# DVE's program begins with the first image's statistics and moments; work on constants stands behind them

## The chip, the cores and the metric

One core of a Trainium2 chip runs the whole kernel in one launch. The metric is device microseconds (us) of one execution; the figure quoted for a kernel is the median of several runs.

## The reference

32 images of 256 channels and 64 x 64 positions go through one layer: a normalization over the channels, a gate computed from the image's mean that picks the larger of two affine maps for each channel, then a normalization of each position (a token), a router that chooses 2047 of 4096 tokens, and a feed-forward network for those.

```python
x = x + _L0_conv_ref(_ln_c(x), L0_conv_w1, L0_conv_b1, L0_conv_w2, L0_conv_b2)
t = _to_tokens(x)
t = t + _L0_ffn_ref(_ln_t(t), L0_ffn_attention_mask, L0_ffn_wr, L0_ffn_br, L0_ffn_w1, L0_ffn_b1, L0_ffn_w2, L0_ffn_b2)
...
def _ln_c(v, eps=1e-6):
    m = jnp.mean(v, axis=1, keepdims=True)
    s = jnp.var(v, axis=1, keepdims=True)
    return (v - m) / jnp.sqrt(s + eps)
...
weights = (jnp.einsum('bsd,do->bso', x, wr) + br)[..., 0]
_, idx = jax.lax.top_k(weights, k)
sel_idx = idx[:, :kk]
h = jax.nn.gelu(jnp.einsum('bkd,dh->bkh', sel, w1) + b1)
y = jnp.einsum('bkh,hd->bkd', h, w2) + b2
y = y * w_sel[..., None]
```

## The kernel before

The tokens of an image lie in a tile T (128 partitions, 32 blocks of 256 channels; three such tiles take turns). An image passes through stages that are spread over four periods, so that while one image is in the feed-forward network the next three are in earlier stages. Each engine's order of stages within a period is a table of numbers (AT); the engines keep step by semaphores alone. The first four periods are a ramp in which only the first images are in flight; a period with all stages runs for the images after that.

The stages that matter here, for the first image: SP loads T in eight chunks of 512 KB (s_xt0 to s_xt7). DVE takes 32 statistics, one for each block (stage N1, `bn_stats`), then the moments and three Newton steps for 1/sqrt (stage N1M: `moments`, `newton`), and signals s_mom. ACT normalizes T in 32 activations (stage NORM); PE sums the normalized rows; then the gate (SUM, SE1 to SE4) goes between PE, DVE and ACT; then the stages CV and N2 make the second input, TK and RANK choose tokens, POOL scatters the chosen rows to a table in HBM, and the feed-forward network begins.

What stands ahead of the stages:

- SP issues, in this order on its one queue, the eight chunks of image 0, fifteen small loads of constants (s_const), and the two weight matrices of 1 MB each (s_wload). Then it waits for s_const, issues six writes of one row each into the tables in HBM (s_zrow), and waits for those. Then come its stages: chunks of image 1, of which the first waits for s_stat0 (DVE's 32 statistics), between chunks of X, the first image in channel order.
- ACT begins with a wait for s_const and s_zrow; then NORM waits for s_mom. The table load that ACT's first activation needs stands between.
- PE begins with a product of a ones matrix and the router's weights (rws, L470). It waits for s_const and for s_wsplit, and signals s_rws; the ones matrix lies in the third tile T, where `ones_sq`, `tri_f` and the raw weights have a staging area.
- DVE begins with six memsets. Then it waits for s_const, makes three small tiles from constants (L757 to L759, which signal s_wsplit), waits for s_rws and takes the product out of PSUM (L761). Then come its stages; behind stage N1M of the first image stands `split_weights`, which waits for s_wload and splits the weights in four instructions (L765 to L768). SP's loads of the third image wait for the end of that (s_wsplit at 2).

`link` makes DVE wait for its own instruction before the next that reads the result (s_chain).

Of the kernel before, what the change touches and what calls it, by code (L numbers as in the profile page):

```python
# [5 lines left out]
ALU = mybir.AluOpType  # L6
# [9 lines left out]
DMA = 16  # L16
# [82 lines left out]
def metaformer_kernel(nc, x, x_tokens, conv_w1, conv_b1, conv_w2, conv_b2, router_w, router_b, ffn_w1, ffn_b1,  # L99
# [27 lines left out]
    with ctx:  # L127
        def sb(name, shape, dt):
            return ctx.enter_context(nc.sbuf_tensor(name, shape, dt))

        def sem(name):
            return ctx.enter_context(nc.semaphore(name))
# [17 lines left out]
        tri = sb("tri", [P, P], BF16)  # L150
# [9 lines left out]
        rw = sb("rw", [P, HALVES], F32)  # L160
        rb = sb("rb", [P, 1], F32)
        rw_sum = sb("rw_sum", [P, 1], F32)
        rw_c = sb("rw_c", [P, HALVES, 32], F32)
# [39 lines left out]
        y_ps, h_ps, aux_ps = psum[0:2], psum[2:4], psum[4:4 + AUX]  # L203
# [6 lines left out]
        s_const = sem("s_const")  # L210
# [4 lines left out]
        s_wsplit = sem("s_wsplit")  # L215
        s_rws = sem("s_rws")
# [132 lines left out]
        ones_sq = stage_area[:, 6 * H:6 * H + P]  # L349
        tri_f = stage_area[:, 6 * H + P:6 * H + 2 * P]  # L350
# [115 lines left out]
        def _(pe):  # L466
            pe.wait_ge(s_const, DMA * 15)
            pe.wait_ge(s_wsplit, 1)
            for h in range(HALVES):
                rws = nc.tensor.matmul(aux_ps[0][:, 0:1], ones_sq, rw[:, h:h + 1],  # L470
                                       start=(h == 0), stop=(h == HALVES - 1))
            rws.then_inc(s_rws, 1)

# [264 lines left out]
        def _(dve):  # L738
# [3 lines left out]
            def mark(ins):  # L742
                chain["here"] += 1
                ins.then_inc(s_chain, 1)
                return chain["before"] + chain["here"]

            def link(ins):
                dve.wait_ge(s_chain, mark(ins))
# [4 lines left out]
            nc.vector.memset(ones_c[:, 0:1], 1.0)  # L753
            nc.vector.memset(ones_row[:], 1.0)
            nc.vector.memset(ones_b[:], 1.0).then_inc(s_zero, 1)
            dve.wait_ge(s_const, DMA * 15)
            nc.vector.memset(rw_c[:, :, 1:32], 0.0)  # L757
            nc.vector.tensor_copy(rw_c[:, :, 0], rw[:])
            nc.vector.tensor_copy(tri[:], tri_f).then_inc(s_wsplit, 1)  # L759
            dve.wait_ge(s_rws, 1)  # L760
            link(nc.vector.tensor_scalar(rw_sum[:], aux_ps[0][:, 0:1], -1.0, None, ALU.mult))  # L761

            def split_weights():
                dve.wait_ge(s_wload, 2 * DMA)
                nc.vector.tensor_copy(w1_hi[:], w1_raw)  # L765
                link(nc.vector.tensor_copy(w2_hi[:], w2_raw))
                nc.vector.tensor_tensor(w1_lo[:], w1_raw, w1_hi[:].bitcast(F32), ALU.subtract)
                link(nc.vector.tensor_tensor(w2_lo[:], w2_raw, w2_hi[:].bitcast(F32), ALU.subtract))  # L768
                dve.sem_inc(s_wsplit, 1)
# [205 lines left out]
            def low_half(b, q, s):  # L975

                dve.wait_ge(s_ghi, STEPS * b + s + 1)
                if s >= LO_RING:
                    dve.wait_ge(s_mm2, products(b, s - LO_RING))
                elif later(b, 1):  # L980
                    dve.wait_ge(s_mm2, products(b - 1, STEPS + s - LO_RING))
                nc.vector.tensor_tensor(g_lo[place(q, s, LO_RING)][:], g[place(q, s, G_RING)][:],  # L982
                                        g_hi[s % HI_RING][:].bitcast(F32), ALU.subtract).then_inc(s_glo, 1)

            def period(p):
                if p.full:
                    chain.setdefault("first", chain["before"] + chain["here"])
                    chain["before"] = chain["first"] + chain.get("each", 0) * (p.b - FIRST_FULL)
                    chain["here"] = 0
                elif p.b == FIRST_FULL + N_FULL:  # L990
                    chain["before"], chain["here"] = chain["first"] + chain["each"] * N_FULL, 0
                for s in range(STEPS):
                    for job in p.jobs("DVE", 2 * s):
                        stage(p, job)
                        if job == ("N1M", AHEAD, 1) and p.offsets == (AHEAD,):
                            split_weights()
                    if s == 0 and -1 in p.offsets:
                        low_half(*p.image(-1), STEPS - 1)
                    if s > 0 and 0 in p.offsets:
                        low_half(*p.image(0), s - 1)  # L1000
                    for job in p.jobs("DVE", 2 * s + 1):
                        stage(p, job)
                if p.full:
                    chain["each"] = chain["here"]

            run(dve, period)


# [50 lines left out]
```

## Time and profile before

| | us |
|---|---|
| median of 3 runs | 4171.35 (4168.57 to 4171.62) |
| profiled execution, its time | 4167.44 |
| profiled execution, span of its instructions | 4165.6 |
| PE matmul busy | 4012.1 (96%) |
| DVE busy | 3404.3 (82%) |
| ACT busy | 3201.2 (77%) |
| POOL busy | 1572.9 (38%) |

The span is counted from the first instruction; the profiled execution's time is 1.84 us longer than its span. Busy shares are means over the whole span, and the ramp at its beginning looks unlike the rest, so the timeline of the first 60 us has to be read by itself.

### The profile page before, as it was taken

Reading aid. Unit: us, or ns where it says so; the run is one execution under the profiler, and the core shown is the slowest. Engines: PE = TensorE matmul, PEld = TensorE weight load, DVE = VectorE, ACT = ScalarE, POOL = GpSimd, SP = SyncE. Lnnn points to the kernel's source line nnn. Section 1 sums busy time; section 2 is a strip of 40 time slices with the busy share of each in tenths; the row PEclk is TensorE's granted clock in tenths of the full one; section 3 lists DMA queues with packets and bytes.
Section 4 is the critical chain, followed back from the end, with each engine's and each line's share of the span. In section 5 each row is a group of like instructions: output and inputs, shape, how many; then the busy total and the mean of one; then the engine's idle time right before and its main releaser. Section 6 shows DMA issues by size and latency. Waiting matters only on the chain.

```text
span 4165.6 us, 85204 instructions
## 1 busy us (share of the span) xinstructions
PE 4012.1 (96%) x24900; PEld 3209.9 (77%) x24900; DVE 3404.3 (82%) x9230; ACT 3201.2 (77%) x5954; POOL 1572.9 (38%) x1541
## 2 busy tenths in 40 slices
PE   4499999999999999999999999999999999999998
PEld 2377778877778877778877788877778877777877
DVE  6788888888888888888888888888888888888753
ACT  3578878778878777878778878778878777878765
POOL 0333344433334443334443334443334443334441
PEclk8699999999999999999999999999999999999999
DMA  5445444445444445444445444445444445444330
GB/s 166 138 151 172 147 157 149 157 139 174 150 150 149 157 140 173 152 148 150 157 143 171 151 147 152 155 141 173 156 142 152 154 148 167 160 138 135 105 107 31
DMA packets 436235, 614.89 MB, mean 148 GB/s; under 512 B 42688, under 2 KB 314754, under 8 KB 435740
## 3 DMA queue, kind: packets, MB, share of 16 engines
q1 hardware_dynamic: 362012, 473.43, 35.7%
q0 software_dynamic: 73728, 135.56, 9.2%
q8 instruction: 226, 3.70, 0.4%
q14 instruction: 269, 2.20, 0.2%
HBM read 339.15 MB, written 337.64 MB: 162 GB/s over the span
## 4 chain that ended last, share of the span: by engine, by line
PE 86%; ACT 6%; DVE 4%; issue 3%; POOL 1%; SPq 0%; DMA 0%; POOLq 0%; DVEq 0%; ACTq 0%
PE psum L610 31%; PE psum L622 31%; PE psum L475 15%; ACT T L661 4%; PE psum L565 3%; PE psum L515 3%; POOL x_table L442 1%; ACT g L723 1%; PE psum L503 1%; PE psum L526 1%; DVE stats L826 1%; ACT g_hi L729 0%; DVE g_lo L982 0%; DVE above L913 0%; DVE T L851 0%
## 5 line engine op out<-in xcount | busy, mean ns | idle before, releaser
L454 POOL DMA_INDIRECT out<-rows x512 | 532.1, 1039 | 2029.3 <-DVE rows L965 1891.6
L442 POOL DMA_INDIRECT x_table<-T,index x1024 | 1039.6, 1015 | 560.1 <-issue 557.1
L723 ACT ACTIVATE g<-psum,fb 128x512 f32<-128x512 f32 x1024 | 704.3, 688 | 318.0 <-PE psum L610 206.3
L982 DVE TENSOR_TENSOR g_lo<-g,g_hi 128x512 fp32r<-128x512 f32 x1024 | 697.3, 684 | 255.8 <-ACT g_hi L729 206.3
L610 PE MATMUL psum<-xs_hi,w_hi 128*128 128x512 f32 x2048 | 850.9, 415 | 14.7 <-DVE xs_lo L972 5.7
L622 PE MATMUL psum<-g_hi,w_hi 128*128 128x512 f32 x2048 | 849.7, 415 | 1.3 <-ACT un L703 1.3
L610 PE MATMUL psum<-xs_lo,w_hi 128*128 128x512 f32 x2048 | 803.2, 392 | 0.0
L610 PE MATMUL psum<-xs_hi,w_lo 128*128 128x512 f32 x2048 | 801.2, 391 | 0.0
L622 PE MATMUL psum<-g_hi,w_lo 128*128 128x512 f32 x2048 | 801.1, 391 | 0.0
L622 PE MATMUL psum<-g_lo,w_hi 128*128 128x512 f32 x2048 | 799.8, 391 | 0.0
L729 ACT CAST g_hi<-g 128x512 fp32r<-128x512 f32 x1024 | 635.4, 620 | 14.9
L678 ACT ACTIVATE branch<-psum,coef 128x512 f32<-128x512 f32 x512 | 371.3, 775 | 227.3 <-PE psum L475 176.5
L661 ACT ACTIVATE T<-T,offset,rstd 128x256 f32<-128x256 f32 x1024 | 527.1, 594 | 0.0
L622 PEld LDWEIGHTS psum<-g_hi,w_hi 128*128 128x128 f32 x2048 | 385.2, 188 | 122.4 <-issue 54.9
L833 DVE BATCH_NORM_STATS2 stats<-T 128x6 f32<-128x256 f32 x1024 | 358.4, 412 | 145.4 <-ACT T L652 145.3
L610 PEld LDWEIGHTS psum<-xs_hi,w_hi 128*128 128x128 f32 x2048 | 387.3, 189 | 112.0 <-issue 24.5
L610 PEld LDWEIGHTS psum<-xs_lo,w_hi 128*128 128x128 f32 x2048 | 385.1, 188 | 84.9
L622 PEld LDWEIGHTS psum<-g_hi,w_lo 128*128 128x128 f32 x2048 | 384.4, 188 | 84.5
L610 PEld LDWEIGHTS psum<-xs_hi,w_lo 128*128 128x128 f32 x2048 | 387.0, 189 | 62.2
L622 PEld LDWEIGHTS psum<-g_lo,w_hi 128*128 128x128 f32 x2048 | 386.2, 189 | 62.0
L876 DVE SCALAR_TENSOR_TENSOR branch<-psum,coef,branch 128x512 f32<-128x512 f32 x512 | 361.9, 747 | 87.8 <-ACT branch L678 87.4
L882 DVE SCALAR_TENSOR_TENSOR X<-branch,coef,X 128x512 f32<-128x512 f32 x512 | 359.6, 743 | 0.0
(119 smaller groups left out, 5447.5 us busy)
## 6 DMA issues: line engine op xcount, KB each, us to landing
T<-x_tokens SPq DMA_DIRECT2D x256, 512.0 KB, 6.1
X<-x SPq DMA_DIRECT2D x256, 512.0 KB, 4.6
out<-T SPq DMA_DIRECT2D x256, 512.0 KB, 4.7
rows<-x_table SPq DMA_DIRECT2D x128, 520.0 KB, 3.9
x_table<-T,index POOLq DMA_INDIRECT x1024
out<-rows POOLq DMA_INDIRECT x512, 2.4
T<-ffn_w SPq DMA_DIRECT2D x2, 1024.0 KB, 6.5
cw<-conv_w SPq DMA_DIRECT2D x2, 128.0 KB, 4.2
```

The lines of the kernel that those rows point to most:

```text
L442: pool.indirect_dma_start(x_table[q], IndirectOffsetOnAxis(ap=index[:, j:j + 1], axis=0), T[q][:, j, :], None, bounds_check=CHOSEN - 1, oo ...
L454: pool.indirect_dma_start(out, IndirectOffsetOnAxis(ap=row_id, axis=0), rows[k][:, i, 0:C], None, bounds_check=ROWS - 1, oob_is_err=False) ...
L475: return nc.tensor.matmul(out, src, ident[:], is_transpose=True, skip_group_check=True, **flags)
L610: m = nc.tensor.matmul(bank[:], w[:, half, h * P:(h + 1) * P], v[f % 2][:, half, :], start=(n == 0), stop=(n == 5))
L622: m = nc.tensor.matmul(y_ps[half][:], w[:, h, half * P:(half + 1) * P], v[:], start=(h == 0 and n == 0), stop=(h == HB - 1 and n == 2))
L661: a = nc.scalar.activation(row, row, ACT.Identity, bias=offset1[:, j:j + 1], scale=rstd[0][:, j:j + 1])
L678: nc.scalar.activation(branch[h][:], p.bank(job, h)[:], ACT.Identity, bias=coef[:, h, 3:4], scale=coef[:, h, 2:3]).then_inc(s_branch, 1)
L723: nc.scalar.activation(fresh[:], h_ps[s % 2][:], ACT.Gelu_apprx_tanh, bias=fb1[:, h:h + 1]).then_inc(s_g, 1)
L729: nc.scalar.copy(g_hi[s % HI_RING][:], fresh[:]).then_inc(s_ghi, 1)
L876: nc.vector.scalar_tensor_tensor(branch[h][:], p.bank(job, h)[:], coef[:, h, 0:1], branch[h][:], ALU.mult, ALU.max).then_inc(s_max, 1)
L882: nc.vector.scalar_tensor_tensor(at, branch[h][:], coef[:, h, 1:2], at, ALU.add, ALU.add).then_inc(s_x2, 1)
L982: nc.vector.tensor_tensor(g_lo[place(q, s, LO_RING)][:], g[place(q, s, G_RING)][:], g_hi[s % HI_RING][:].bitcast(F32), ALU.subtract).then_ ...
```

## The change

DVE's four instructions on constants, with their two waits, are put into a function `prepare`, which is called behind the first image's N1M and ahead of `split_weights`. The product of PE goes to another PSUM bank (h_ps[0] in place of aux_ps[0]), as DVE now reads it later than before and the first bank of aux_ps is the one that stage NORM of PE writes.

```diff
-                rws = nc.tensor.matmul(aux_ps[0][:, 0:1], ones_sq, rw[:, h:h + 1],
+                rws = nc.tensor.matmul(h_ps[0][:, 0:1], ones_sq, rw[:, h:h + 1],
                                        start=(h == 0), stop=(h == HALVES - 1))
...
-            dve.wait_ge(s_const, DMA * 15)
-            nc.vector.memset(rw_c[:, :, 1:32], 0.0)
-            nc.vector.tensor_copy(rw_c[:, :, 0], rw[:])
-            nc.vector.tensor_copy(tri[:], tri_f).then_inc(s_wsplit, 1)
-            dve.wait_ge(s_rws, 1)
-            link(nc.vector.tensor_scalar(rw_sum[:], aux_ps[0][:, 0:1], -1.0, None, ALU.mult))
+            def prepare():
+                dve.wait_ge(s_const, DMA * 15)
+                nc.vector.memset(rw_c[:, :, 1:32], 0.0)
+                nc.vector.tensor_copy(rw_c[:, :, 0], rw[:])
+                nc.vector.tensor_copy(tri[:], tri_f).then_inc(s_wsplit, 1)
+                dve.wait_ge(s_rws, 1)
+                link(nc.vector.tensor_scalar(rw_sum[:], h_ps[0][:, 0:1], -1.0, None, ALU.mult))
...
                         if job == ("N1M", AHEAD, 1) and p.offsets == (AHEAD,):
+                            prepare()
                             split_weights()
```

DVE, from its last memset on, before (rw_c, tri and rw_sum are the small tiles made from constants):

```order
L755 MEMSET ones_b 128x128
L757 MEMSET rw_c 128x2x31 [waits s_const]
L758 COPY rw_c<-rw 128x2
L759 CAST tri<-T 128x128
L761 TENSOR_SCALAR rw_sum<-psum 128x1 [waits s_rws]
L826 BN_STATS stats<-T 128x6 [waits s_xt0,s_chain]
L826 BN_STATS stats<-T 128x6 x3
L826 BN_STATS stats<-T 128x6 [waits s_xt1]
```

DVE at the same place, now (line numbers are one higher from the new function on):

```order
L753 MEMSET ones_c 128x1
L754 MEMSET ones_row 128x32
L755 MEMSET ones_b 128x128
L827 BN_STATS stats<-T 128x6 [waits s_xt0]
L827 BN_STATS stats<-T 128x6 x3
L827 BN_STATS stats<-T 128x6 [waits s_xt1]
```

The statistics now stand directly behind the memsets, and the first of them waits for nothing but the first chunk of T.

DVE around the last instruction of the moments (offset, which signals s_mom), before:

```order
L776 SCALAR_TENSOR_TENSOR rstd<-norm_tmp,rstd 128x32 [waits s_chain]
L840 SCALAR_TENSOR_TENSOR offset<-mean,rstd 128x32 [waits s_chain]
L765 CAST w_hi<-T 128x2048 [waits s_wload]
L766 CAST w_hi<-T 128x2048
L767 TENSOR_TENSOR w_lo<-T,w_hi 128x2048 [waits s_chain]
L768 TENSOR_TENSOR w_lo<-T,w_hi 128x2048
```

and now:

```order
L777 SCALAR_TENSOR_TENSOR rstd<-norm_tmp,rstd 128x32 [waits s_chain]
L841 SCALAR_TENSOR_TENSOR offset<-mean,rstd 128x32 [waits s_chain]
L758 MEMSET rw_c 128x2x31 [waits s_const]
L759 COPY rw_c<-rw 128x2
L760 CAST tri<-T 128x128
L762 TENSOR_SCALAR rw_sum<-psum 128x1 [waits s_rws]
L766 CAST w_hi<-T 128x2048 [waits s_wload,s_chain]
L767 CAST w_hi<-T 128x2048
```

The four instructions on constants came to stand between the moments and the split of the weights, with both their waits.

ACT's program begins, in both kernels alike, with these rows (offset and rstd come from the moments; s_zrow tells of the six row writes):

```order
L661 ACT_TABLE_LOAD [waits s_mom,s_zrow]
L661 ACTIVATE T<-T,offset,rstd 128x256 [waits s_const]
L661 ACTIVATE T<-T,offset,rstd 128x256 x31
L666 ACTIVATE hid<-psum,cb 128x1 [waits s_hid]
L670 ACTIVATE delta<-pre 128x8 [waits s_pre]
```

Nothing moved there, nor on PE, POOL and SP.

## Rows read from the trace of the kernel before

**Rows 1.** The whole execution: busy time, and PE's busy tenths in 40 slices.

```profile
PE 4012.1 (96%) x24900; PEld 3209.9 (77%) x24900; DVE 3404.3 (82%) x9230; ACT 3201.2 (77%) x5954; POOL 1572.9 (38%) x1541
...
PE   4499999999999999999999999999999999999998
```

**Rows 2.** Two stretches: length, each engine's busy us (instructions), granted clock, DMA share, GB/s.

```profile
54.00:218.00 164.00, 84.19 (x635) 64.22 (x635) 129.08 (x389) 83.81 (x160) 32.57 (x32) 0.67 0.41 132
218.00:4051.00 3833.00, 3811.88 (x23747) 3057.05 (x23746) 3215.05 (x8713) 3039.05 (x5662) 1516.96 (x1482) 1.00 0.46 150
```

**Rows 3.** Timeline, 0 to 60: start us, duration us, engine, line, what [idle before, releaser].

```profile
18.75 0.11 DVE L757 MEMSET rw_c<- 128x62 f32 x1 [17.47 <-DMA fb<-ffn_b]
...
20.18 0.16 DVE L761 TENSOR_SCALAR rw_sum<-psum 128x1 f32<-128x1 f32 x1 [1.17 <-PE psum L470]
20.28 0.25 SPq L375 DMA_DIRECT2D x_table<-spare_row  x1
20.37 10.55 DVE L826 BATCH_NORM_STATS2 stats<-T 128x6 f32<-128x256 f32 x32
30.96 0.22 DVE L782 TENSOR_TENSOR norm_tmp<-stats 128x32 f32<-128x32 f32 x1
31.00 0.40 SPq L355 DMA_DIRECT2D T<-x_tokens  x1
...
34.45 0.19 DVE L840 SCALAR_TENSOR_TENSOR offset<-mean,rstd 128x32 f32<-128x32 f32 x1
34.56 1.22 DVE L765 CAST w_hi<-T 128x2048 fp32r<-128x2048 f32 x1
34.75 1.28 ACT L661 ACT_TABLE_LOAD   x1 [34.75 <-DVE offset L840]
...
36.04 15.84 ACT L661 ACTIVATE T<-T,offset,rstd 128x256 f32<-128x256 f32 x32
...
39.16 2.28 DVE L768 TENSOR_TENSOR w_lo<-T,w_hi 128x2048 fp32r<-128x2048 f32 x1
...
53.03 0.69 DVE L844 COPY sums<-psum 128x512 f32<-128x512 f32 x1 [11.59 <-PE psum L515]
...
56.98 1.40 DVE L826 BATCH_NORM_STATS2 stats<-T 128x6 f32<-128x256 f32 x4
```

**Rows 4.** The last chunk of T for image 0: issue's start, time to landing.

```profile
L355 SPq DMA_DIRECT2D T<-x_tokens x1: 1344/1344/1344, 6.6 to 6.6; - x1
...
DMA to landing us min/median/max: 8.8/8.8/8.8
```

**Rows 5.** DMA from 0 to 32, the last constants: KB, us from issue to landing.

```profile
fb<-ffn_b SPq DMA_DIRECT2D x1, 1.0 KB, 2.8
```

**Rows 6.** The second weight matrix: issue's start, time to landing.

```profile
L369 SPq DMA_DIRECT2D T<-ffn_w x1: 470/470/470, 16.9 to 16.9; - x1
...
DMA to landing us min/median/max: 7.7/7.7/7.7
```

**Rows 7.** DMA packets, all queues, from 24.0 to 24.2.

```profile
DMA packets 2, 0.00 MB, mean 5 GB/s; under 512 B 1, under 2 KB 2, under 8 KB 2
```

**Rows 8.** Two short stretches, columns as in Rows 2.

```profile
20.40:24.00 3.60, 0.00 (x0) 0.00 (x0) 3.60 (x12) 0.00 (x0) 0.00 (x0) 1.00 0.98 337
...
24.40:31.00 6.60, 0.00 (x0) 0.00 (x0) 6.57 (x21) 0.00 (x0) 0.00 (x0) 1.00 0.00 0
```

**Rows 9.** The four loads of X up to 62 (L402), us from issue.

```profile
DMA to landing us min/median/max: 5.3/7.4/9.5
```

**Rows 10.** The chain of waits from 54 to 218: its lines, and three pieces (start us, us, what).

```profile
by line: issue 16.2%; POOL x_table L442 15.2%; PE psum L475 6.5%; DVE X L882 6.5%; DVE stats L826 6.4%; DVE stats L833 4.9%; PE psum L515 3.9%; DVE branch L876 3.7%; DVE above L913 2.7%; PE psum L565 2.5%; DVE count L918 2.4%; ACT T L661 2.
...
61.76 1.42 DVE X L882 x2
...
193.89 1.91 issue
...
214.39 2.94 PE psum L610 x6
```

## The prediction

> **What bounds the kernel now.** The busy times come first. PE is busy for 96% of the span, and in 40 slices it is full from the third to the last but one; only the first two slices, some 210 us, are thin [rows 1]. The stretches say the same: from 218 to 4051 us PE is busy for 3811.88 of 3833 us at the full clock of 2.4 GHz, while from 54 to 218 it is busy for 84.19 of 164 us [rows 2]. So there are two kernels in one: a long part in which PE sets the pace, and a ramp that delays the moment at which this part begins. A change in DVE's first instructions can't touch PE's 3812 us. What it can do is move the whole program to the left, and it is worth just as much as the ramp becomes shorter.
>
> The timeline of the ramp comes next [rows 3]. DVE has stood still for 17.47 us when the constants let it go on at 18.75. It waits another 1.17 us for PE's product, the 32 statistics run from 20.37 to 30.9, and the moments until 34.6. ACT's very first instruction, the table load, starts at 34.75, right behind them, and the first image's normalization goes from 36.04 to 51.9. The statistics need the tokens alone, and those were issued first: the last chunk has landed at 6.6 + 8.8 = 15.4 us [rows 4]. DVE thus stands idle while its data lies ready; that is the time the change goes for.
>
> **What the change removes and adds, step by step.**
>
> *DVE's statistics.* A group of four takes 10.55 / 8 = 1.32 us [rows 3], and a chunk of 512 KB needs 1.56 us at the 337 GB/s of a full stretch [rows 8], so DVE keeps up with the chunks and has finished the last group at 15.4 + 1.3 = 16.7. The moments take from 30.96 to 34.64, 3.7 us [rows 3], and end at 20.4 in place of 34.6. DVE's own gain is 14.2 us. The waits for seven more landings cost nothing: each is hidden by the chunk that is still on its way.
>
> *The moved instructions.* From L757's start at 18.75 to L761's end at 20.34, PE's product in between, it was 1.6 us [rows 3]. They now stand from 20.4 to about 22.0. The wait for constants is over by then (18.7). Behind them on DVE is the split of the weights, which can't begin before the second matrix has landed, at 16.9 + 7.7 = 24.6 [rows 6]; so the 1.6 us lie in that wait and cost nothing. If this cover were gone they still would not be late: the split takes 34.56 to 41.4, 6.9 us [rows 3], would end at 31.5, and the next that DVE owes anyone is the copy of the sums, at 53.03 before and some 43.5 after. PE has nothing between its product and the first normalized rows, so its later start harms nobody; the other PSUM bank belongs to the first product of the network, which comes at 214.39 [rows 10].
>
> *What is late next.* This is the step at which I leave DVE's 14.2 us. ACT's first instruction waits for two things: the moments (s_mom) and the six row writes into the tables (s_zrow). Those writes are issued behind everything else on SP's queue, the last at 20.28 + 0.25 us [rows 3], and no view gives their landing. Before, they were long done when the moments came; now they are what ACT waits for. Their landing is bounded so. A small load with little ahead of it, the last of the constants, landed 2.8 us after its issue [rows 5]; that would give 20.53 + 2.8 = 23.3. But the DMA engines are 98% busy with the weights from 20.4 to 24.0 [rows 8], and the last traffic is two packets between 24.0 and 24.2, one under 512 bytes and one under 2 KB, the sizes of such a row's two parts [rows 7]; behind them comes nothing until 31 [rows 8]. The last rows therefore went behind the weights. The weights were reported at 24.6, about half a microsecond behind their last packets. I take 25.1 for the sixth row, another half microsecond for six small completions one behind another; it is an estimate, and its ends are 23.3 (nothing ahead of the rows) and 24.1 + 2.8 = 26.9 (a full small landing counted from the last packet).
>
> The Trainium skill has a rule for this place ("DMA: Bandwidth & Descriptors", section "Queues, rings and completion order"): "On each SDMA engine descriptors are consumed in ring order". By it the rows start behind the weights whatever their size, and the saving is near 9.5 us; without it, it would be 34.75 - 23.4 = 11.4. The packets between 24.0 and 24.2 agree with the rule.
>
> *The sum.* ACT begins at 25.1 + 0.1 (the hand-over from the moments took 34.64 to 34.75) = 25.2 in place of 34.75: 9.55 us earlier, by the ends 7.8 to 11.4. Of DVE's 14.2 us some 4.7 are lost to the row writes.
>
> *What follows ACT.* SP's first chunk of image 1 waits for the statistics and the row writes; it started at 31.00 and will start near 25.1, only 5.9 us earlier. There is room for that: a load of X lands in 5.3 to 9.5 us [rows 9], and DVE first writes into X at 61.76 [rows 10]; image 1's first statistics come at 56.98 [rows 3]. From 31 us on, PE, DVE, ACT and POOL follow one another: the chain from 54 to 218 goes over POOL's scatter (15.2%), flips on PE, statistics and maxima on DVE [rows 10], and each of these waits for the one before, none for a time of day. So I carry the 9.55 us through to the first product of the network, from 214.39 to about 204.8, and from there through the 3812 us of PE.
>
> The profiled execution: span 4165.6 - 9.5 = 4156.1, time 4167.44 - 9.5 = 4157.9. The median of the runs stands 3.9 us above the profiled one, and I subtract from the median: 4171.35 - 9.5 = **4161.8 us**, 0.23% less. A measurement can tell about 0.2% from no change, here 8.3 us, so the forecast lies just beyond that border, at 4163.0.
>
> **The clock in the ramp.** From 54 to 218 us the granted clock is 0.67 on average [rows 2]: it goes between 1.2 and 2.4 GHz, a third of the time at the upper. PE's named lines hold 6.5 + 3.9 + 2.5 = 12.9% of that chain, 21 us [rows 10]. Were the third at full clock lost, the chain would be 7 us longer; were the other two thirds won, 7 us shorter. Nothing in the change asks for either, but work that begins at another moment may meet the clock differently. The three runs before lie 3.05 us apart; I take that, 1.5 us either way, as the size of what the ramp does by itself.
>
> On that the Trainium skill says that what watches PE's activity "doesn't reset when your kernel starts" ("TensorE: Matmul & The Clock Gate", section "What's actually happening"). By it the ramp would differ from run to run of the same kernel, by the moment at which it meets the clock; one trace can't show that.
>
> **The rivals.**
>
> 1. *ACT doesn't wait for the rows*, because they land by 20.4 us: the saving is DVE's, 14.2 us, and the time 4157.1. For it: before, nobody was seen to wait for them. Against it: the last is issued at 20.28 and nothing lands in under 2.8 us.
> 2. *Loads become the bound.* If the ramp followed SP's loads of image 1 and X in place of ACT, only 5.9 us would be gained: 4165.5. Against it are the 20 us between landing and use.
> 3. *Nothing arrives:* a later stage in the ramp waits for something that hasn't moved, and takes the time back: 4171. For it, 16.2% of the chain from 54 to 218 is issue, time for which the view names no cause [rows 10]. Against it: it lies in small pieces, the longest 1.91 us.
> 4. *Slower.* The place is the ramp's PE work between ACT's last normalized row and the first product. If the earlier start sets its bursts so that the clock stays at 1.2 GHz throughout, the third now at full clock takes twice as long: 7 us if only the chain's PE time counts, 84.19 / 3 = 28 if all of it surfaces. From 9.5 us on the kernel is slower than before, from 17.8 on by over 0.2%. In the middle, at 18, it would be 4171.35 - 9.5 + 18 = 4179.9. Against it: ACT feeds PE at the same pace as before, and every pause keeps its length.
>
> **How the numbers follow.** The forecast, with its bounds of the row writes and 1.5 us either way for the ramp, has 0.80: 4159 to 4165. Rival 1 has 0.06, rival 2 0.05, rival 3 0.05, rival 4 0.04. The range reaches down to rival 1 and up to rival 2: 4157.2 to 4165.6. Faster by over 0.2% (under 4163.0): 0.67 of the forecast's 0.80 and rival 1, 0.73. Within 0.2%: the rest of the forecast, rivals 2 and 3, and a third of rival 4, 0.24. Slower: 0.03.
>
> **What would show it.** In the profile after: DVE's statistics in eight groups, the last ending near 16.7, the moments near 20.4; ACT's table load near 25.2 with 4.7 us between it and the moments, its end of normalization near 42.4; SP's first chunk of image 1 near 25.1; L761's successor near 22 and the split from 24.6 to 31.5; the first product near 204.8 and a span near 4156. A table load at 20.5 speaks for rival 1; a first product at 208 or 214 with the load at 25 for rivals 2 and 3; a granted clock near 0.5 in the whole ramp for rival 4. The prediction is wrong if ACT starts before 23 or after 27, or if ACT's shift and that of the first product differ by more than 3 us.

## The result, and the profile after

| | us |
|---|---|
| before, median of 15 runs | 4170.29 (4168.57 to 4172.06) |
| the changed kernel, median of 15 runs | 4159.6 (4157.83 to 4162.58) |
| ratio, with its 95% interval | 0.9975 (0.9967 to 0.9983) |
| the changed kernel again, 11 runs beside 21 of before | 4160.66 against 4169.75, ratio 0.9977 (0.9968 to 0.9986) |
| predicted | 4161.8 (4157.2 to 4165.6) |

The change makes the kernel 10.7 us faster in the first measurement and 9.1 us in the second; 9.5 us was forecast. That is 0.25% and 0.22%, just beyond the 0.2% that the forecast took as the border of what a measurement can tell. Both intervals exclude no change; their near ends, 0.17% and 0.14%, lie under that border. The profiled execution has a span of 4157.3 us, 8.3 less than before.

The timeline of the changed kernel, in the places of [rows 3] (start us, duration us, engine, line, what, and in brackets the idle time and its end; line numbers are one higher from the new function on):

```profile
4.91 11.82 DVE L827 BATCH_NORM_STATS2 stats<-T 128x6 f32<-128x256 f32 x32 [3.63 <-DMA T<-x_tokens]
...
16.76 0.21 DVE L783 TENSOR_TENSOR norm_tmp<-stats 128x32 f32<-128x32 f32 x1
...
20.23 0.25 SPq L375 DMA_DIRECT2D x_table<-spare_row  x1
20.27 0.19 DVE L841 SCALAR_TENSOR_TENSOR offset<-mean,rstd 128x32 f32<-128x32 f32 x1
20.42 0.11 DVE L758 MEMSET rw_c<- 128x62 f32 x1
...
21.84 0.16 DVE L762 TENSOR_SCALAR rw_sum<-psum 128x1 f32<-128x1 f32 x1 [1.17 <-PE psum L470]
24.69 1.23 DVE L766 CAST w_hi<-T 128x2048 fp32r<-128x2048 f32 x1 [2.69 <-DMA T<-ffn_w]
25.27 1.28 ACT L661 ACT_TABLE_LOAD   x1 [25.27 <-DMA x_table<-spare_row]
25.30 0.40 SPq L355 DMA_DIRECT2D T<-x_tokens  x1
...
26.57 15.83 ACT L661 ACTIVATE T<-T,offset,rstd 128x256 f32<-128x256 f32 x32
...
43.55 0.69 DVE L845 COPY sums<-psum 128x512 f32<-128x512 f32 x1 [11.97 <-PE psum L515]
...
204.15 0.80 PE L610 MATMUL psum<-xs_hi,w_hi 128*128 128x512 f32 x1 [4.55 <-DVE xs_lo L973]
```

DVE starts its statistics at 4.91 us, when the first chunk has landed, and follows the loads; statistics and moments are over at 20.5 in place of 34.6. ACT's table load starts only at 25.27, and what ended its wait is named in the brackets: not DVE, as before, but a write of a row into a table. The 4.8 us between 20.46 and 25.27 are the part of DVE's gain that doesn't arrive. The split of the weights has its own wait, for the weights, 2.69 us long, and the four moved instructions (20.42 to 22.0) lie in front of that wait. The network's first product comes at 204.15 in place of 214.39.

The stretches of the changed kernel, in the places of [rows 2] (length, busy us of PE, PEld, DVE, ACT, POOL with instructions, granted clock, DMA share, GB/s):

```profile
54.00:208.00 154.00, 81.95 (x610) 63.02 (x609) 123.30 (x371) 82.49 (x157) 32.87 (x32) 0.65 0.44 141
208.00:4042.00 3834.00, 3811.60 (x23746) 3056.92 (x23745) 3216.32 (x8713) 3039.14 (x5662) 1521.13 (x1483) 1.00 0.46 150
```

The long part is what it was: 3811.60 us of PE against 3811.88. All of the gain is in the ramp.

### The profile page after: what moved, and what is told of

Same layout as the page of the kernel before. It is cut to its first block, busy times and chain, and to the rows that moved or that the text cites. A ratio compares the mean times of both kernels' runs of the same rounds, so it can differ in the third digit from the quotient of the medians.

```text
span 4157.3 us, 85204 instructions
## 1 busy us (share of the span) xinstructions
PE 4014.9 (97%) x24900; PEld 3213.8 (77%) x24900; DVE 3406.6 (82%) x9230; ACT 3201.5 (77%) x5954; POOL 1577.2 (38%) x1541
## 4 chain that ended last, share of the span: by engine, by line
PE 86%; ACT 6%; DVE 3%; issue 3%; POOL 1%; DMA 0%; SPq 0%; POOLq 0%; ACTq 0%; DVEq 0%
PE psum L610 31%; PE psum L622 31%; PE psum L475 15%; ACT T L661 4%; PE psum L565 3%; PE psum L515 3%; POOL x_table L442 1%; ACT g L723 1%; PE psum L503 1%; PE psum L526 1%; ACT g_hi L729 1%; DVE g_lo L983 0%; DVE above L914 0%; ACT xs_hi L695 0%; DVE T L852 0%
```

## Experiments

Two theories were put against each other. Theory A: ACT's start at 25.3 us is set by the six row writes, which stand behind the weights on SP's queue, and whatever ACT gains or loses there arrives at the end one to one, apart from the clock that the ramp meets. Theory B: the ramp takes part of a shift back, or the loads of image 1 and X become its bound. All medians below stand beside runs of the kernel before on the same chip, whose medians were 4169.77 (first four) and 4169.75 us (last four).

### ACT's wait for the row writes moved to where it is needed

The row writes read the tile `un`. ACT writes that tile first in stage XN, in which it reads the chosen rows, at 195.3 us in the changed kernel; so the wait may stand there.

```diff
             act.wait_ge(s_const, DMA * 15)
-            act.wait_ge(s_zrow, 2 * TURN * DMA)
             run(act, period)
...
                 elif kind == "XN":
+                    if type(b) is int and b == 0 and k == 0:
+                        act.wait_ge(s_zrow, 2 * TURN * DMA)
                     act.wait_ge(s_rows[k], DMA * (b + 1))
```

> The changed kernel with ACT's wait for the six row writes moved from the head of ACT's program to the first read of the chosen rows, some 180 us later, which is the first place where ACT writes the tile that the row writes read. Theory A (the row writes alone hold ACT from 20.4 to 25.3 us, and the ramp carries ACT's start through): table load near 20.6, 4.7 us earlier than the changed kernel, first product of the network near 199.5 in place of 204.15, time near 4159.6 - 4.7 = 4154.9 us. Theory B (once ACT is earlier, the loads of image 1 and X, which still start near 25.3, become the bound): table load near 20.6 as well, but the first product stays near 204 and the time near 4159.6.

Measured: 4156.05 us (4154.23 to 4156.43), ratio to before 0.9965 (0.9951 to 0.9978). Its timeline:

```profile
20.46 0.19 DVE L842 SCALAR_TENSOR_TENSOR offset<-mean,rstd 128x32 f32<-128x32 f32 x1
20.74 1.28 ACT L661 ACT_TABLE_LOAD   x1 [20.74 <-DVE offset L842]
...
25.24 0.40 SPq L355 DMA_DIRECT2D T<-x_tokens  x1
...
199.56 0.80 PE L610 MATMUL psum<-xs_hi,w_hi 128*128 128x512 f32 x1 [4.55 <-DVE xs_lo L974]
```

The table load is released by the moments again, 4.53 us earlier than in the changed kernel, and the first product comes 4.59 us earlier, although SP's first load of image 1 stays at 25.2. Theory A gave 199.5 for the first product; theory B, 204, is out. The median gains 3.6 us on the first measurement of the changed kernel and 4.6 on the second; it lies 1.1 us above the 4154.9 of theory A.

### The same in the kernel before

The same edit, in the kernel before.

> The kernel before, with ACT's wait for the row writes moved in the same way and nothing else. Theory A (before, ACT stands for the moments, and the row writes have landed 9 us earlier): table load stays at 34.75, time 4170.3, no change. Rival (the wait at the head costs ACT something of its own, whatever the moments do): 1 us or more under 4170.

Measured: 4169.87 us (4166.79 to 4171.32), ratio 0.9999 (0.9989 to 1.0008); the table load starts at 34.72. Its timeline, which is used again below:

```profile
36.01 15.83 ACT L661 ACTIVATE T<-T,offset,rstd 128x256 f32<-128x256 f32 x32
...
53.74 1.05 PE L526 MATMUL psum<-ones_f,sums 128*128 128x1 f32 x8 [0.79 <-DVE sums L845]
...
55.05 0.61 PE L533 MATMUL psum<-pooled,cw 128*128 128x1 f32 x4 [0.25 <-DVE pooled L857]
...
213.64 0.79 PE L610 MATMUL psum<-xs_hi,w_hi 128*128 128x512 f32 x1 [4.54 <-DVE xs_lo L973]
```

The row writes cost the kernel before nothing. Their wait became the bound only through the change.

### The row writes ahead of the weights

```diff
-            sp.dma_start(w1_raw, ffn_w1.rearrange("(h p) m -> p h m", p=P)).then_inc(s_wload, DMA)
-            sp.dma_start(w2_raw, ffn_w2.rearrange("(h p) m -> p h m", p=P)).then_inc(s_wload, DMA)
             sp.wait_ge(s_zero, 2)
...
                 sp.dma_start(x_table[q][SLOTS - 1:SLOTS, C:ROW], spare[0:1, :]).then_inc(s_zrow, DMA)
+            sp.dma_start(w1_raw, ffn_w1.rearrange("(h p) m -> p h m", p=P)).then_inc(s_wload, DMA)
+            sp.dma_start(w2_raw, ffn_w2.rearrange("(h p) m -> p h m", p=P)).then_inc(s_wload, DMA)
             sp.wait_ge(s_zrow, 2 * TURN * DMA)
```

> The changed kernel with SP's six row writes issued ahead of the two weight loads in place of behind them; ACT's wait stays at its head. Theory A (the rows landed at 25.2 because they stood behind 2 MB of weights): the rows, last issued near 19.6, land 2.8 us or less later, ACT's table load starts between 21.5 and 23, 2.3 to 3.8 us earlier, time 4156 to 4157.5; the second weight matrix lands near 27, the split ends near 34, ahead of the copy of the sums near 41. Rival (a row write takes its 5 us whatever is ahead of it): table load near 24.6, time near 4159.

Measured: 4155.01 us (4154.68 to 4155.94), ratio 0.9963 (0.995 to 0.9977). Its timeline:

```profile
20.20 0.25 SPq L373 DMA_DIRECT2D x_table<-spare_row  x1
20.49 0.41 SPq L374 DMA_DIRECT2D T<-ffn_w  x1
...
21.31 1.28 ACT L661 ACT_TABLE_LOAD   x1 [21.31 <-DMA x_table<-spare_row]
...
29.00 1.23 DVE L766 CAST w_hi<-T 128x2048 fp32r<-128x2048 f32 x1 [6.77 <-DMA T<-ffn_w]
...
33.61 2.28 DVE L769 TENSOR_TENSOR w_lo<-T,w_hi 128x2048 fp32r<-128x2048 f32 x1
...
39.59 0.69 DVE L845 COPY sums<-psum 128x512 f32<-128x512 f32 x1 [3.69 <-PE psum L515]
...
202.09 0.80 PE L610 MATMUL psum<-xs_hi,w_hi 128*128 128x512 f32 x1 [4.54 <-DVE xs_lo L973]
```

With no weights ahead of them, the rows release ACT 21.31 - 20.20 = 1.1 us after the last is issued; behind the weights it was 25.27 - 20.23 = 5.0. So it is standing behind the weights that holds them. Whether the order on the queue alone does it, or the weights' traffic would also hold rows on another queue, no run separates. Theory A's sizes missed here: the table load lies 0.2 us outside the forecast of 21.5 to 23 and the median 1.0 us under that of 4156 to 4157.5. The weights land later than the forecast of 27: DVE's split begins at 29.0 and ends near 35.9. This still costs nothing: behind the split DVE waits another 3.69 us for the sums. In the changed kernel that wait is 11.97 us; so wide is the cover over the split. The first product of this execution came only 2.06 us earlier than in the changed kernel, for 3.97 us at ACT, at a granted clock of 0.65 in place of 0.68 from normalization to first product; its median shows nothing of that.

### The moved instructions between statistics and moments

```diff
+                        if job == ("N1", AHEAD, CHUNKS - 1) and p.offsets == (AHEAD,):
+                            prepare()
                         if job == ("N1M", AHEAD, 1) and p.offsets == (AHEAD,):
-                            prepare()
                             split_weights()
```

> The changed kernel with the four instructions on constants between the 32 statistics and the moments, in place of behind the moments. Theory A (all that counts is that the moments end before the row writes land): the constants are there at 18.6, the moments end near 24.0, ACT's table load stays at 25.3 and the time at 4159.6. Rival (it is the place behind the moments that brings the gain): the table load moves with the moments, 3.6 us later than in the changed kernel, time near 4163.

Measured: 4160.62 us (4159.48 to 4162.89), ratio 0.9977 (0.9968 to 0.9987). Its timeline:

```profile
20.18 0.16 DVE L762 TENSOR_SCALAR rw_sum<-psum 128x1 f32<-128x1 f32 x1 [1.16 <-PE psum L470]
23.87 0.19 DVE L841 SCALAR_TENSOR_TENSOR offset<-mean,rstd 128x32 f32<-128x32 f32 x1
...
25.87 1.28 ACT L661 ACT_TABLE_LOAD   x1 [25.87 <-DMA x_table<-spare_row]
...
207.68 0.80 PE L610 MATMUL psum<-xs_hi,w_hi 128*128 128x512 f32 x1 [4.55 <-DVE xs_lo L973]
```

The moments end 3.6 us later than in the changed kernel, at 24.06, and ACT still waits for the rows (0.6 us later in this execution). The median is that of the changed kernel. The profiled execution is one of the two longest of ten, 4162.89 us, and its first product comes 3.5 us later, at a granted clock of 0.65 in place of 0.68 from normalization to first product. So as long as the row writes stand where they do, moving the statistics alone brings the whole gain; the place of the constants relative to the moments brings none.

### Four microseconds more on ACT

```diff
                     if k == 0:
                         act.wait_ge(s_mom, b + 1)
+                        if type(b) is int and b == 0:
+                            for j in range(8):
+                                spot = (branch + g)[j // 2][:, (j % 2) * C:(j % 2 + 1) * C]
+                                nc.scalar.activation(spot, T[q][:, j, 0:C], ACT.Identity,
+                                                     bias=offset1[:, j:j + 1], scale=rstd[0][:, j:j + 1])
```

> The changed kernel with eight more activations of 128x256 on ACT ahead of the first image's normalization, into tiles that nobody reads before they are written again: a delay of 8 x 0.495 = 4.0 us at the head of the ramp and nothing else. Theory A (the ramp carries ACT's start through one to one): first product 4.0 us later than the changed kernel, time near 4163.6. Rival (the ramp has room and takes part of a shift back): less than 2 us, time at 4161.5 or below.

Measured: 4164.17 us (4162.77 to 4166.55), ratio 0.9987 (0.9978 to 0.9996): 4.6 and 3.5 us more than the two medians of the changed kernel. Its timeline:

```profile
30.65 15.81 ACT L666 ACTIVATE T<-T,offset,rstd 128x256 f32<-128x256 f32 x32
...
48.36 1.63 PE L526 MATMUL psum<-ones_f,sums 128*128 128x1 f32 x8 [0.79 <-DVE sums L850]
...
50.24 1.01 PE L533 MATMUL psum<-pooled,cw 128*128 128x1 f32 x4 [0.25 <-DVE pooled L862]
...
209.29 0.80 PE L610 MATMUL psum<-xs_hi,w_hi 128*128 128x512 f32 x1 [4.54 <-DVE xs_lo L978]
```

The normalization starts at 30.65, 4.08 us later, and the first product comes at 209.29, 5.14 us later. The shift arrives whole, with 1.06 us on top of it in this trace. Nearly all of that is in two products on PE, which took 1.63 and 1.01 us in place of the changed kernel's 1.05 and 0.61 (its rows are shown below): the granted clock was 0.59 from 48 to 51.5 us, and 0.89 at the same place there. The rival, that the ramp has room, is out.

### The changed kernel and the kernel before once more

> The changed kernel once more, unchanged. Theory A (what lies between ACT's start and the shift of the first product, and of the last, is the clock that the ramp happens to meet): the table load starts within 0.7 us of 25.3 again, the stretches of 1.2 and 2.4 GHz in the ramp fall otherwise, and the first product comes anywhere from 204 to 208; time 4159.6 within 1.5. Rival (the extra microsecond over the forecast is a fixed gain of the order of instructions): first product at 204.15 within 0.3, and the same stretches of the clock counted from ACT's start.

> The kernel before once more, for a second trace. Theory A: table load at 34.75 within 0.3, first product between 212.5 and 216, by the clock. Rival: 214.39 within 0.3.

Measured: the changed kernel 4160.66 us (4158.21 to 4162.74), table load at 25.77, first product at 204.77; the kernel before 4170.39 us, one run, table load at 34.60, first product at 215.02. For the kernel before, the same program, theory A was right: the table load came 0.15 us earlier, the first product 0.63 us later. For the changed kernel its numbers held, but its reason missed: the first product moved 0.62 us, of which the table load had moved 0.50, and the stretches of the clock did not fall otherwise, with 0.65 from 54 to 204 us in both traces. The rival was right on the clock and missed on the first product, which it had at 204.15 within 0.3. A third trace settles it: the kernel before with the wait moved, in the old order of instructions, took 213.64 - 36.01 = 177.63 us from normalization to first product, the changed kernel 177.58 and 177.70. So the extra gain over the forecast is none of the new order.

### A version that beats both

The wait moved as in the first experiment, and ACT's table load taken out of the way by a one-column activation at the head of its program.

```diff
+            act.wait_ge(s_zero, 2)
+            nc.scalar.activation(hid[:], ones_f[:], ACT.Identity, bias=ones_f[:, 0:1])
             act.wait_ge(s_const, DMA * 15)
-            act.wait_ge(s_zrow, 2 * TURN * DMA)
             run(act, period)
```

> The version with ACT's wait for the row writes late (first experiment), and in addition a one-column activation on a tile of ones at the head of ACT's program, so that the table load of 1.28 us happens before the moments are there. Theory A: table load near 2 us, first normalization near 20.6 in place of 22.03, 1.3 to 1.4 us more gained: time near 4156.05 - 1.4 = 4154.7, below both kernels. Rival (the loads of image 1 and X, from 25.2 us on, are the bound by now): 4156 as in the first experiment.

Measured: 4154.27 us (4153.84 to 4156.31), ratio 0.9963 (0.9949 to 0.9977). Its timeline:

```profile
0.75 1.28 ACT L736 ACT_TABLE_LOAD   x1 [0.75 <-PEq L1056]
...
20.31 0.19 DVE L844 SCALAR_TENSOR_TENSOR offset<-mean,rstd 128x32 f32<-128x32 f32 x1
20.61 15.84 ACT L661 ACTIVATE T<-T,offset,rstd 128x256 f32<-128x256 f32 x32 [18.27 <-DVE offset L844]
...
199.74 0.79 PE L610 MATMUL psum<-xs_hi,w_hi 128*128 128x512 f32 x1 [4.55 <-DVE xs_lo L976]
```

The normalization starts 1.42 us earlier than in the first experiment, and the median is 1.8 us lower. In the trace the first product came no earlier (199.74 against 199.56). The runs of the two overlap, so the last 1.8 us are likely but not shown. That this version beats the changed kernel is: on the same chip its five runs lie between 4153.84 and 4156.31, the eleven of the changed kernel between 4158.21 and 4162.74, and the medians are 6.4 us apart.

## Why the prediction was right, and where it was not

**DVE's steps.** The statistics were to end at 16.7, the moments at 20.4, the moved instructions near 22.0, and the split was to begin at 24.6. They end at 16.7, 20.46 and 22.0, and it begins at 24.69. The waits for the chunks and the 1.6 us of the moved instructions cost nothing, as forecast; the experiment with the row writes first shows that the split itself could come 4 us later still.

**What is late next.** The forecast put ACT's start at 25.2, held by the row writes; it is 25.27, and the brackets name them. That the estimate hit within 0.1 us is partly luck: in three more traces in which the rows hold ACT it is 25.41, 25.77 and 25.87. The rule quoted from the Trainium skill ("DMA: Bandwidth & Descriptors", section "Queues, rings and completion order"), that each engine takes descriptors in ring order, agrees with the runs: 5.0 us with the weights ahead and 1.1 without. The lower bound that went with it, 23.3, was wrong. It took a small load's 2.8 us for the least that a row write needs, and so did the argument against rival 1 ("nothing lands in under 2.8 us"). Without the weights ahead the rows would have let ACT start near 21.3, 2 us below that bound. The value taken stood because the rows were behind the weights.

**One to one through the ramp.** This was argued from the chain and is now measured. The start of the first image's normalization and the time from there to the network's first product (both from one trace each), and the median time of eight programs:

| program | normalization starts | to first product | median us | median less start |
|---|---|---|---|---|
| before | 36.04 | 178.35 | 4170.29 | 4134.3 |
| before, wait late | 36.01 | 177.63 | 4169.87 | 4133.9 |
| changed, eight more activations | 30.65 | 178.64 | 4164.17 | 4133.5 |
| changed, constants between | 27.17 | 180.51 | 4160.62 | 4133.5 |
| changed | 26.57 | 177.58 | 4159.6 | 4133.0 |
| changed, row writes first | 22.60 | 179.49 | 4155.01 | 4132.4 |
| changed, wait late | 22.03 | 177.53 | 4156.05 | 4134.0 |
| changed, wait late, early table load | 20.61 | 179.13 | 4154.27 | 4133.7 |

Over 15.4 us of start the last column stays within 1.9 us, though a start from one trace is good to half a microsecond only (the changed kernel's second trace has 27.07). Rivals 2 and 3 would show as a column that grows as the start gets smaller. Rival 4, a slower clock in the whole ramp, didn't come: 0.65 after, 0.67 before.

**Where it missed.** "Every pause keeps its length" and the ramp as a mere shift: ACT's start moved 9.48 us, the first product 10.24. The traces show where. The sums' product on PE, in the kernel before and then in the changed one (start, duration):

```profile
53.78 1.47 PE L526 MATMUL psum<-ones_f,sums 128*128 128x1 f32 x8 [0.80 <-DVE sums L844]
...
55.50 1.01 PE L533 MATMUL psum<-pooled,cw 128*128 128x1 f32 x4 [0.25 <-DVE pooled L856]
```

```profile
44.30 1.05 PE L526 MATMUL psum<-ones_f,sums 128*128 128x1 f32 x8 [0.79 <-DVE sums L845]
...
45.60 0.61 PE L533 MATMUL psum<-pooled,cw 128*128 128x1 f32 x4 [0.25 <-DVE pooled L857]
```

The same instructions took 0.42 and 0.40 us less. The granted clock (third number from the right) was 0.61 over them in the kernel before and 0.89 in the changed one; the third row is the kernel before with the wait moved:

```profile
53.50:57.00 3.50, 2.48 (x12) 2.31 (x12) 0.54 (x4) 0.26 (x1) 0.00 (x0) 0.61 0.00 0
```

```profile
44.00:47.50 3.50, 2.33 (x16) 2.17 (x17) 1.36 (x6) 0.26 (x1) 0.00 (x0) 0.89 0.00 0
```

```profile
53.50:57.00 3.50, 2.39 (x16) 2.22 (x17) 1.36 (x6) 0.26 (x1) 0.00 (x0) 0.91 0.00 0
```

That is 0.8 us that the forecast had put into its 1.5 us for the ramp without a sign. It is the clock that the profiled execution of the kernel before met, and not the change: in the trace of that third row the old order has the short products too (1.05 and 0.61 us), and against it the changed kernel's normalization starts 9.44 us earlier and the first product comes 9.49 earlier. Where the clock is the same, the mere shift of the forecast holds. At the other end of the program the profiled execution gave back more: the shift was 9.8 us up to PE's pause behind 4046.64 us (4036.82 in the changed kernel) and 8.4 at the last product. There PE makes one of its last pauses, and the granted clock over 20 us is (before, then after, same columns as above)

```profile
4045.00:4065.00 20.00, 16.22 (x69) 13.18 (x69) 5.35 (x8) 11.59 (x20) 7.03 (x7) 0.91 0.41 132
```

```profile
4035.00:4055.00 20.00, 15.88 (x63) 12.92 (x61) 5.42 (x8) 10.04 (x18) 7.46 (x8) 0.83 0.41 132
```

In the second traces it is the other way round, 0.83 for the kernel before and 0.91 for the changed one. So this is no part of the change, and a span from one profile (8.3 us here) is the poorer measure of it than the medians (10.7 and 9.1). The Trainium skill's sentence that what watches PE "doesn't reset when your kernel starts" ("TensorE: Matmul & The Clock Gate", section "What's actually happening") agrees with the two traces of the kernel before, in which the product of the sums took 1.47 us and 1.24. Of the 2.2 us between forecast and first median, 1.06 come from the median of before, which is 4170.29 over 15 runs and was 4171.35 over 3. The rest is a saving of 10.7 in place of 9.5 us, and in the second measurement it was 9.1.

## What to carry to other kernels

When a program's first stage is brought forward, its gain ends at the next wait in front of the engine behind it, so list every semaphore that this engine's first instruction waits for, and what stands ahead of each on its queue. A wait at the head of a program that costs nothing today may be the bound tomorrow; put it where its data is first touched, as the first experiment did. In this kernel, which runs full after a ramp, time saved at the head of the ramp arrived whole, and a plot of time against that start, over some variants, shows it better than one pair of traces.

## What the runs showed of the hardware

The last of six writes of a row (1 KB and 16 bytes in turn) to HBM released its waiter 1.1 us after its issue with no weights ahead of it on the queue, and 5.0 us behind 2 MB of weights. The 2.8 us of the last small load told neither. And the clock at both ends of the program, where PE pauses, moves single executions: between the first traces of the two kernels by 0.8 us in two products of the ramp, and by 1.4 us the other way at the last pauses. From normalization to first product the ten traces lie between 177.5 us (wait late) and 180.5 us (constants between), with no order by the start. Four of them, the kernel before with the wait moved among them, lie within 0.2 us of each other at the short end; from 17.3 to 22 us behind the start of normalization their granted clock was 0.79 to 0.83, and that of the six others 0.50 to 0.67.
